# One program for each engine: an attention begun in the one before, and the second part's FFN in another order

### Which function is being tuned?

```python
# x: (4, 1024, 128) float32; 16 heads everywhere
xn = layernorm(x)
# first layer: softmax attention over all 1024 tokens, heads of 8, and a linear layer of FP6-quantized xn
x = x + L0_attn(xn) + L0_ffn(xn)
xn = layernorm(x)
x = x + L1_attn(xn) + L1_ffn(xn)

# L1_attn: heads of 64, a state carried along the sequence
q, k, v = l2norm(silu(xn @ Wq)), l2norm(silu(xn @ Wk)), silu(xn @ Wv)
g, beta, A = sigmoid(xn @ Wf - dt_bias), sigmoid(xn @ Wb), exp(-exp(A_log))
for t in range(T):
    o[t] = (q[t] @ state) * g[t]
    state = A * state + beta[t] * outer(k[t], v[t])
y = (rmsnorm(o) * norm_w * sigmoid(xn @ Wg + bg)) @ Wo

# L1_ffn: six layers, each an attention in windows of 32 and a gated FFN
for i in range(6):
    q, k, v = split(shift_tokens(x) @ Wqkv[i])
    q, k = rotary(l2norm(q) * q_scale[i]), rotary(l2norm(k) * k_scale[i])
    x = local_attention(q, k, v) @ Wo[i] + x
    xn = layernorm(shift_tokens(x)) * ln_g[i] + ln_b[i]
    a, gate = split(xn @ W1[i] + b1[i])
    x = (a * gelu(gate)) @ W2[i] + b2[i] + x
```

### Which lines change?

There is one block. Each engine branches once: VectorE, ScalarE and TensorE ahead of all their work, GpSimd and SyncE after the parts of L0 that both parts share. Every phase function now returns its programs, and these run one after the other in the same branch.

```diff
+        @block.vector
+        def _(dve):
+            def program(plan):
+                l0["dve"](dve, plan)
+                l1["dve"](dve, plan)
+                ffn["dve"](dve, plan)
+                store["dve"](dve, plan)
+            by_plan(dve, keep, program)
```

```diff
 # l1, TensorE
-                for n in range(none + outs):
+                for part in range(2):
+                    l0_pe["values"](last, QUADS - 1, part)
+                l0_pe["turn_xn2"](last - 1)
+                pe.wait_ge(l0["xn2_kept"], last)
+                pe.wait_ge(l0["exp_done"], 2 * HEADS * plan.queries)
+                pe.wait_ge(l0["max_done"], 2 * HEADS * plan.queries)
+                for n in range(last):
                     mm = pe.matmul(PD[:, 1, n * HEADS:n * HEADS + HEADS], XN[:, n, :], wb[:], start=True, stop=True)
                 mm.then_inc(s["b_ready"], 1)
                 for n in range(none):
                     project(n, n, 1, None, "k_ready", ("k_kept", n - 1) if n else None)
+                    if n == 0:
+                        turn_back()                      # turn_o(last), turn_out(last)
+                        pe.wait_ge(s["b_kept"], 1)
                     if n > 1:
                         accumulate(n - 2)
-                    project(n, n, 2, None, "v_ready", ("v_kept", n - 1) if n else None, bank=PA)
+                    project(n, n, 2, None, "v_ready", ("v_kept", n - 1) if n else None, bank=PD)
+                    if n == 0:
+                        l0_pe["project"](last)
...
+                    if n == 1:
+                        last_inputs()                    # turn_xn2(last), its beta
 # l1, VectorE
+                l0_dve["divide"](last, l0_ch)
+                for x in (St, zeros):
+                    dve.memset(x[:], 0.0).then_inc(s["st_zeroed"], 1)
+                l0_dve["residual"](last, l0_ch)
+                for step in range(4):
+                    l0_dve["norm2"](last, l0_ch, step)
```

The FFN phase's waits on L1 take the place of the barrier. Its `second_part` has new orders on TensorE, VectorE, ScalarE and GpSimd. VectorE's, in full:

```diff
                 def second_part(n):
-                    if real(n + 1) and (n + 1 == 0 or steps[n + 1][0] > steps[n + 1 - 1][0]):
-                        tables(n + 1)
-                    if whole(n + 1):
-                        rotate_q(n + 1, 0)
-                    if whole(n - 2):
-                        norm_x(n - 2)
-                    if whole(n + 1):
-                        rotate_q(n + 1, 1)
-                    if real(n + 1):
-                        rotate_k(n + 1, 0)
-                    if whole(n + 1):
-                        norm_q(n + 1)
-                    if real(n + 1):
-                        norm_k(n + 1)
-                    if real(n + 1) or whole(n - 2):
-                        roots_floor(sums(plan, n + 1, n - 2))
-                        roots_shift(sums(plan, n + 1, n - 2))
-                        roots_guess(sums(plan, n + 1, n - 2))
-                    if whole(n):
-                        maxima(n, 0)
-                        maxima(n, 1)
-                    if real(n + 1) or whole(n - 2):
-                        roots_done(n + 1 + 1)
-                    if whole(n - 2):
-                        normalize_x(n - 2)
                     if real(n + 1):
                         rotate_k(n + 1, 1)
                     if whole(n):
-                        add_up(n, 0)
-                        add_up(n, 1)
-                        invert(n)
                         divide(n, 0)
+                    if whole(n - 1):
+                        output(n - 1)
+                    if real(n + 1) or whole(n - 2):
+                        roots_done(n + 1 + 1)
                     if whole(n + 1):
                         scale_q(n + 1)
                     if whole(n - 2):
                         gated(n - 2)
                     if whole(n):
                         divide(n, 1)
-                    if whole(n - 1):
-                        output(n - 1)
                     if whole(n - 2):
                         add(n - 2)
                     if real(n + 1):
                         scale_k(n + 1)
+                    if real(n + 2) and (n + 2 == 0 or steps[n + 2][0] > steps[n + 2 - 1][0]):
+                        tables(n + 2)
+                    if whole(n + 2):
+                        rotate_q(n + 2, 0)
+                    if whole(n - 1):
+                        norm_x(n - 1)
+                    if whole(n + 2):
+                        rotate_q(n + 2, 1)
+                    if real(n + 2):
+                        rotate_k(n + 2, 0)
+                    if whole(n + 2):
+                        norm_q(n + 2)
+                    if real(n + 2):
+                        norm_k(n + 2)
+                    if real(n + 2) or whole(n - 1):
+                        roots_floor(sums(plan, n + 2, n - 1))
+                        roots_shift(sums(plan, n + 2, n - 1))
+                        roots_guess(sums(plan, n + 2, n - 1))
+                    if whole(n + 1):
+                        maxima(n + 1, 0)
+                        maxima(n + 1, 1)
+                        add_up(n + 1, 0)
+                    if real(n + 2) or whole(n - 1):
+                        roots_done(n + 2 + 1)
+                    if whole(n - 1):
+                        normalize_x(n - 1)
+                    if whole(n + 1):
+                        add_up(n + 1, 1)
+                        invert(n + 1)
```

The store turns each tile straight from XA as soon as its last FFN step is done, without ScalarE's copies:

```diff
-                        act.activation(tile[halfrows(half), k, :], placed(XA, half, t - plan.first), ACT.Copy)\
-                           .then_inc(copied, 1)
...
-                    pe.wait_ge(copied, 2 * k + 2)
-                    pe.transpose(turned[:, k, 0:P], tile[:, k, :], ident[:]).then_inc(ready, 1)
+                    pe.wait_ge(f["xa_kept"], plan.before[plan.steps.index((DEPTH - 1, t, True))] + 1)
+                    if k > 1:
+                        pe.wait_ge(added, k - 1)
+                    for half in (0, 1):
+                        r = halfrows(half)
+                        mm = pe.transpose(place(k)[:, half], placed(XA, half, t - plan.first), ident[r, r])
+                    mm.then_inc(ready, 1)
```

More of the change, by code:

```diff
@@ L319, in l0_phase @@
                  "out_kept", "y_ready", "y_used", "xn2_ready", "xn2_turned", "xn2_kept", "xa_set"]
-        s = {n: sem("l0_" + n) for n in names}
-        block = ctx.enter_context(nc.Block())
+        s = keep["l0"] = {n: sem("l0_" + n) for n in names}
         def in_turn(k):
@@ L352, in l0_phase, with l0_pool @@
         W_TURN = NT - 2
-        @block.gpsimd
-        def _(pool):
+        def l0_pool(pool, then):
             for m in (ident, identb):
@@ L410, in follow, with l0_act @@
                             .then_inc(s["xa_set"], 1)
-            by_plan(pool, keep, follow)
-        @block.scalar
-        def _(act):
+            then(follow)
+        def l0_act(act, plan):
             def keep_w():
@@ L532, in follow, with l0_pe @@
                     tile(i, last)
[L533 to L541, removed]
+            keep["l0_act"] = {"keep_o": keep_o, "keep_out": keep_out, "keep_xn2": keep_xn2}
+            follow(plan)
+        def l0_pe(pe, plan):
             pe.wait_ge(s["ident_set"], 2)
@@ L717, in follow @@
                     tile(i, last)
[L718 to L728, removed]
+            keep["l0_pe"] = {"values": values, "turn_o": turn_o, "turn_out": turn_out, "project": project,
+                             "turn_xn2": turn_xn2}
+            follow(plan)
         def statistics(dve, ch, tiles):
@@ L889, in follow @@
                     tile(i, last)
[L890 to L896, removed]
+                reached[plan.first] = ch.n
+            reached = {}
+            keep["l0_dve"] = {"divide": divide, "residual": residual, "norm2": norm2, "ch": ch, "reached": reached}
+            follow(plan)
+        return {"sp": l0_sp, "pool": l0_pool, "act": l0_act, "pe": l0_pe, "dve": l0_dve}
 def l1_attn_phase(nc, io, keep):
@@ L980, in follow, with l1_act @@
                                        ALU.mult).then_inc(s["gw_ready"], 1)
[L982 to L986, removed]
+            follow(plan)
+        def l1_act(act, plan):
+            l0_act = keep["l0_act"]
             def follow(plan):
                 none, outs, _ = counts(plan)
+                last = plan.queries - 1
                 def keep(n, dst, ready, kept, func, bank=PB):
@@ L1009, in keep_qkv @@
                     keep(m, qs, "q_ready", "q_kept", ACT.Silu)
+                    if n == 0:
+                        l0_act["keep_out"](last)
                     if m > 0:
@@ L1021, in keep_qkv @@
                     square(n, ks, "k_kept", sqb, "sqk")
+                    if n == 0:
+                        l0_act["keep_xn2"](last)
                     if n > 0:
@@ L1051, in follow @@
                 keep_qkv(0)
+                act.wait_ge(s["b_ready"], 2)
+                act.activation(bt[:, last], PA[:, 0, 0:HEADS], ACT.Sigmoid).then_inc(s["b_kept"], 1)
                 gates(0)
@@ L1064, in follow, with l1_pe @@
```

(166 more changed lines are left out.)

185 lines of the change are left out of this document (87 added, 98 removed).

### What does the profiler show before the change?

How to read it: one execution, slowest core, us unless ns; L and a number is a source line. 1 busy time by engine, 2 the same in 40 slices (tenths; PEclk the granted TensorE clock), 3 DMA queues, 4 the chain that set the end, 5 groups by cost and what they waited for, 6 DMA issues and landing times. The chain is left out here.

```text
span 1066.8 us, 24922 instructions; the slowest of 8 cores (1045.6 to 1066.8 us)
## 1 busy us (share of the span) xinstructions
PE 841.2 (79%) x9825; PEld 567.3 (53%) x9825; DVE 847.0 (79%) x1791; ACT 611.7 (57%) x1123; POOL 337.0 (32%) x610
## 2 busy tenths in 40 slices
PE   1658888778859888456889898778889898989874
PEld 0314655555644566224656666545566566656663
DVE  6979888889436686665998999778899999989962
ACT  1655776777826652143566666556566676666651
POOL 7068810000002321255323332342333234323410
PEclk9999999999979998677999999989999999999995
DMA  5500000000000000211131153025212511522110
GB/s 165 150 2 1 3 2 2 2 3 2 3 3 1 1 2 1 92 51 40 44 77 42 40 141 76 5 52 142 66 41 82 132 47 41 145 64 51 41 41 8
DMA packets 35253, 50.74 MB, mean 48 GB/s; under 512 B 6960, under 2 KB 19502, under 8 KB 34350
## 3 DMA queue, kind: packets, MB, share of 16 engines
q1 hardware_dynamic: 28358, 38.46, 14.2%
q10 hardware_dynamic: 6760, 10.48, 3.1%
HBM read 21.45 MB, written 0.20 MB: 20 GB/s over the span
## 5 line engine op out<-in xcount | busy, mean ns | idle before, releaser
L1706 PE MATMUL PR<-Wqkv,XA 128*128 128x512 f32 x320 | 181.6, 652 | 39.1 <-ACT sqa L1540 15.2
L819 DVE TENSOR_REDUCE mxh<-pS 128x1 f32<-128x512 f32 x256 | 159.1, 684 | 20.1 <-PE pS L610 15.7
L513 ACT ACTIVATE PT<-pE 128x512 f32<-128x512 f32 x256 | 135.2, 608 | 35.5 <-PE pE L623 34.6
L1458 POOL TENSOR_TENSOR qc<-qc,t2q 128x512 f32<-128x512 f32 x52 | 65.1, 1273 | 232.7 <-DVE t2q L1949 226.7
L623 PE MATMUL pE<-qTe,kT 64*128 64x128 bf16 x1024 | 83.6, 223 | 7.7 <-ACT PT L513 7.1
L1706 PEld LDWEIGHTS PR<-Wqkv,XA 128*128 128x128 f32 x320 | 51.1, 200 | 63.3 <-issue 59.6
L1458 POOL TENSOR_TENSOR kc<-kc,t2k 128x512 f32<-128x512 f32 x54 | 69.1, 1299 | 45.8 <-DVE t2k L1949 45.7
L635 PE MATMUL pO<-PT,Vaug 128*9 128x128 f32 x2048 | 69.0, 278 | 0.0
L1570 ACT ACTIVATE kT<-PS 64x512 f32<-64x512 f32 x108 | 63.9, 592 | 8.8 <-PE PS L1722 5.9
L1777 PE MATMUL PO<-V,TP 128*32 128x128 f32 x1664 | 57.1, 278 | 14.8 <-POOL V L1492 10.8
L610 PE MATMUL pS<-kT,qTm 64*128 64x512 bf16 x128 | 48.2, 440 | 22.4 <-DVE mxh L819 16.8
(11 more groups left out here) (297 smaller groups left out, 2034.2 us busy)
## 6 DMA issues: line engine op xcount, KB each, us to landing
V<-V SPq DMA_DIRECT2D x156, 128.0 KB, 2.4
V<-V SPq DMA_DIRECT2D x104, 64.0 KB, 2.1
Wqkv<-in_L_ffn_Wqkv ACTq DMA_DIRECT2D x4, 1536.0 KB, 6.8
Wqkv<-in_L_ffn_Wqkv SPq DMA_DIRECT2D x2, 1536.0 KB, 9.0
Wo<-in_L_ffn_Wo ACTq DMA_DIRECT2D x4, 512.0 KB, 10.8
W<-in_L_ffn_W ACTq DMA_DIRECT2D x4, 341.0 KB
Wo<-in_L_ffn_Wo SPq DMA_DIRECT2D x2, 512.0 KB, 9.9
W<-in_L_ffn_W SPq DMA_DIRECT2D x2, 341.0 KB
```

The costliest lines, as they stand in the source:

```text
L513: act.activation(PT[:, (n * HEADS + h) % RING, 4 * part:4 * part + 4], pE[:, e % BANKS], ACT.Exp, scale=SCALE0).then_inc(s["exp_done"], 1)
L819: dve.tensor_reduce(mxh[:, h, a:a + 1], pS[:, j % BANKS, :], AX_X, ALU.max).then_inc(s["max_done"], 1)
L1458: ins = pool.tensor_tensor(dst, dst, halves(t2[:])[:, :, e, :], ALU.add)
L1706: pe.matmul(PR[:, h, :], tile(XA, n), Wqkv[:, l % 2, c:c + 512], start=True, stop=True)\
```

### How long did it take before?

| | us |
|---|---|
| time, median of 3 (lowest to highest) | 1067.38 (1066.66 to 1069.44) |
| the profiled execution's own time | 1068.64 |
| its span, core 3 | 1066.8 |
| spans of the even cores | 1045.6 to 1047.8 |
| spans of the odd cores | 1064.2 to 1066.8 |
| busy in core 3: PE, DVE, ACT, POOL | 841.2, 847.0, 611.7, 337.0 |
| busy in core 3 from 470 to 1050 us (580 us): PE, DVE, ACT, POOL | 493.9, 496.0, 349.3, 205.1 |

### What was predicted before the run?

The prediction took the odd cores (1064 to 1067 us) to bound the kernel, the even ones ending near 1046. About -16 us on both parts and -15 from the odd cores' FFN order gave 1036 us, range 1026 to 1053.

### Faster or slower?

The edit saved 2.9% of the run time.

The changed kernel takes 1036.74 us (median of 4; 1034.61 to 1038.53) against 1067.88 us in the same comparison: a ratio of 0.9707, 95% interval 0.9684 to 0.973. That is 31 us less, with 1036 forecast.

What follows compares the result with a forecast made beforehand.

Steps and rivals of the forecast that it cites:

- The seam into the second attention: Between first and second attention, both parts: projections issued ahead of the last tile's tail let VectorE's sum start about 12 us sooner.
- The FFN's start: Entry into the FFN, both parts: loses a block end and a branch, 1 to 2 us less.
- The store: After the last FFN addition, both parts: straight turns need about 1 us instead of 4.1 us, 3 less.
- The branch ahead of all work: At the kernel's beginning, both parts: choosing the branch there may cost 1 us.
- The new FFN order: Odd cores' FFN steps: moved sum and addition fill VectorE's waits, at most 30 us, half expected: about -15 us.
- The first wait: VectorE on odd cores, 26.1 us ahead of the normalization for GpSimd's roots: a 0.68 us sum of exponents now stands ahead.
- The second: VectorE on odd cores, 16.2 us ahead of the gated product for TensorE: the 0.57 us residual addition now stands ahead.
- The way to the other side: Some 24 FFN steps: moved sum and turns expose ScalarE or TensorE 1.3 us each, +31 against -16, 1082 us; slower 0.08.

### Why was the prediction right in its sum, and where it was not in its terms?

What set the time. The prediction said that the odd cores set it and that both parts had to become shorter. That holds: core 7 went from 1066.5 to 1035.2 us and core 0 from 1046.3 to 1031.4 us, and with the old order of FFN steps put back alone the odd cores end near 1050 us, the even ones near 1028, and the kernel took 1053.7 us. The main cause of the outcome is two things of like size: the odd cores' new FFN order, 18.3 us on core 7 (613.5 to 595.2 us; 612.8 with the old order put back), and the seams between phases, 13 us net there. On the three other odd cores a third thing came on top: their first attention's last row maximum ended 3.2 to 4.7 us earlier.

The seam into the second attention. Forecast: 12 us less, since the projections need only tile 0 and can go ahead of the last tile's tail. The stretch from the first attention's last row maximum to the second's first sum of squares fell from 52.1 to 39.9 us on core 7: 12.2. Of the mechanism the prediction named one half. With the tail done first again, in the one block, the stretch is 45.7 us; so about 6 us are the block's end and the second branch, where TensorE had stood idle for 5.98 us, and about 6 the interleaving. By an estimate, over half of the latter is TensorE's clock (the last section). The prediction overlooked that 1.5 to 3.6 us come back later in the second attention on the odd cores (2.0 on core 7).

The FFN's start, forecast at 1 to 2 us: 0.2 us on core 7. VectorE's idle time after the last addition was already 1.5 us, and its 4.5 us clearing of kT follows in both. On core 0 it is 2.7 us. The store, forecast at 3 us: 2.9.

The branch ahead of all work was forecast to cost 1 us, for which no row was given. Its sign was wrong on three of the four odd cores. From the first use of the biases to the first row maximum the odd cores took 53.3 to 53.7 us before and 47.7 after; TensorE's idle time around the branch in the middle, 5.5 to 5.8 us, fell to 1.2, though no run moved the branch alone. The stretch of the row maxima behind it took 1.0 to 2.9 us more, and on core 7, where the biases came into use 3.4 us later than before in this execution, nothing was left of the gain.

Taken together, all but the FFN's order was forecast to give 16 us. On cores 1, 3, 5 and 7 the spans fell by 17, 17, 12 and 13 us apart from the FFN phase. The sum came near although the second attention's loss and the branch's gain were both missing from it, with opposite signs; that is partly luck.

The new FFN order. Forecast: at most 30 us of VectorE's waits (26.1 ahead of the normalization, 16.2 ahead of the gated product) can be filled some 24 times each, by a sum of exponents and a residual addition, and half of that, 15 us, would be gained. Measured: 18.3 us. This is the term whose reasoning failed, in three points:

- The two totals were read as if a like wait stood in each of 24 steps. On core 3 before, the normalization waited 0.78 to 0.80 us in 21 of 26 steps, and 9.1 of its 26.1 us were three long waits (3.42, 2.85 and 2.83 us), which stand unchanged on core 7 after. The gated product waited in 5 of 26 steps only. More than half of its 16.2 us stood in the last two steps (the drain, when no further tile follows), as the first two lines show. An ordinary step has no wait there, as the lines of one step of core 1 before and after show (den the moved sum of exponents, xn the normalization, H the gated product, XB the residual addition, XA the FFN's addition; an idle time stands in brackets):

```profile
1044.18 0.86 DVE L2047 SCALAR_TENSOR_TENSOR H<-PF,ffn_cols,G 128x128 f32<-128x128 f32 x3 [4.70 <-PE PF L1803]
...
1057.50 0.86 DVE L2047 SCALAR_TENSOR_TENSOR H<-PF,ffn_cols,G 128x128 f32<-128x128 f32 x3 [5.45 <-PE PF L1803]
```

```profile
817.15 0.29 DVE L2009 TENSOR_SCALAR xn<-xm,rr 128x128 f32<-128x128 f32 x1 [0.79 <-POOLq L1483]
...
822.28 0.85 DVE L2047 SCALAR_TENSOR_TENSOR H<-PF,ffn_cols,G 128x128 f32<-128x128 f32 x3
...
823.76 0.58 DVE L2040 TENSOR_TENSOR XB<-PM,XA 64x128 f32<-64x128 f32 x2
824.38 0.72 DVE L2057 SCALAR_TENSOR_TENSOR XA<-PF,ffn_cols,XB 64x128 f32<-64x128 f32 x2
```

```profile
786.29 0.67 DVE L2063 TENSOR_REDUCE den<-E 128x8 f32<-128x512 f32 x1
787.16 0.29 DVE L2049 TENSOR_SCALAR xn<-xm,rr 128x128 f32<-128x128 f32 x1 [0.20 <-POOLq L1522]
...
790.17 0.58 DVE L2080 TENSOR_TENSOR XB<-PM,XA 64x128 f32<-64x128 f32 x2
...
792.18 0.86 DVE L2087 SCALAR_TENSOR_TENSOR H<-PF,ffn_cols,G 128x128 f32<-128x128 f32 x3
...
794.07 0.72 DVE L2097 SCALAR_TENSOR_TENSOR XA<-PF,ffn_cols,XB 64x128 f32<-64x128 f32 x2 [0.43 <-PE PF L1859]
```

- The first wait behaved as forecast, and better: the sum of exponents ahead of the roots took it from 0.79 to 0.20 us in an ordinary step, in layers 1 to 4 (17 steps of core 7) from 15.7 to 6.3 us, and did not come to wait for its exponentials, which was the reason to halve the term. With that one sum put back behind the roots the wait was 15.7 us again and the kernel took 1048.5 us, 10 us more. The second gave nothing: in layers 1 to 4 the gated product gained 2.7 us, and the FFN's addition behind it lost 5.4. By the order of the rows, the residual addition used to stand between these two and now stands ahead of both, where an ordinary step had nothing to fill.
- Nearly half of the gain, 8.3 of 18.3 us, was not in the prediction at all. The new order has GpSimd clear V2, a buffer of values, ahead of the sums of step 1, not behind most of them, and so VectorE's first division no longer waits 9.47 us for TensorE's first products with V2. The first layer fell from 109.0 to 100.7 us. In the old order, with only that clearing moved, it is 99.8 us, and the kernel took 1044.3 us instead of 1053.7. The wait of 9.5 us stood in the timeline before; its cause, one row on GpSimd, was not looked up.

So the FFN term was near by errors against each other: a steady gain of 10 us instead of 15, and 8 us at the start instead of none. (Against the old order in the same one block it is 8 and 10 us.) Its size was luck.

The way to the other side was that moved sums and turns expose ScalarE or TensorE for 1.3 us in each step. A trace of it is there, 0.3 us a step ahead of the FFN's addition (5.4 us in 17 steps), which stays with the sum put back; it is less than what the sum saves.

### What carries over to other kernels?

Look at a wait in single steps before its total is multiplied by their number: one row of a line's idle time holds start, steady state and drain, here a wait of 0.79 us in most steps and one that most steps did not have at all. An order that fills steady waits leaves the drain as it is. A single idle interval of 9 us in a pipeline's first steps is worth looking up to its end: here one clearing of a buffer, set ahead of some sums on the same engine, was worth 0.8%. Where an engine waits for a chain on another, put work with ready inputs of about the wait's length right in front of the wait.

### What did the runs show of the hardware?

TensorE's clock is a part of what the last tile's tail costs when it stands alone. On core 7 before, the granted clock fell from 1.00 to 0.50, its lower level of 1.2 GHz, while TensorE waited 4.01 us for the last tile's normalization, ahead of the block's end (the mean from 304 to 310 us is 0.76). It was still 0.50 from 316 to 322 us, and the first four passes of projections took 3.78 us. It is not the block's end that brings this about: with the tail done first in the one block, where the betas wait only 0.37 us, the clock was 0.50 as well and the passes took 3.76 us (core 5). With the tail laid among the projections it was 1.00 there, 2.4 GHz, and they took 1.96 us. Betas and passes together took 6.9 us with the tail first and 3.7 with it laid among the projections, so by an estimate from these rows 3.2 us of the interleaving's 6 are the clock's. The rows are core 7 before (four), core 5 with the tail first, and core 7 after (columns: the stretch, its length, then busy time of PE, weight loads, DVE, ACT and POOL; the granted clock is the third figure from the end):

```profile
296.00:304.00 8.00, 5.87 (x162) 4.76 (x153) 3.33 (x17) 2.83 (x6) 0.57 (x2) 1.00 0.01 4
304.00:310.00 6.00, 1.45 (x7) 0.78 (x7) 3.37 (x17) 0.45 (x2) 0.00 (x0) 0.76 0.00 0
310.00:316.00 6.00, 0.06 (x1) 0.00 (x0) 1.17 (x2) 1.56 (x2) 0.57 (x2) 0.50 0.02 5
316.00:322.00 6.00, 5.96 (x20) 4.45 (x21) 0.00 (x0) 1.56 (x2) 0.00 (x0) 0.50 0.02 4
```

```profile
304.00:310.00 6.00, 3.90 (x16) 3.61 (x17) 1.43 (x8) 1.79 (x3) 0.57 (x2) 0.50 0.00 0
```

```profile
304.00:310.00 6.00, 5.33 (x22) 2.78 (x21) 1.96 (x5) 5.00 (x9) 0.00 (x0) 1.00 0.00 0
```

The Trainium skill's page "TensorE: Matmul & The Clock Gate" (section "What's actually happening") has these two levels, the lower one after idle time; the trace agrees. The clock differs between cores at this place: core 5 after had 0.78 from 304 to 310 us, and there the stretch from the last row maximum to the first sum of squares is 42.8 us, not 39.9.

A branch in the middle of the work cost the odd cores more than the even ones. TensorE stood idle for 5.78 us ahead of the first scores on core 7 before, 2.15 us on core 0, and 1.16 us on both after, without a branch at this place (core 7 before and after; no run moved the branch alone):

```profile
65.98 1.03 PE L610 MATMUL pS<-kT,qTm 64*128 64x512 bf16 x3 [5.78 <-issue]
```

```profile
64.76 1.01 PE L601 MATMUL pS<-kT,qTm 64*128 64x512 bf16 x3 [1.16 <-issue]
```

The Trainium skill's page "Runtime: NRT & Kernel Launch" (section "Instruction fetch mechanics") says that a taken branch to code outside what is fetched waits for a fetch; the odd cores' programs stand behind the even ones', so the rows agree with it, though no run here took the fetch apart. Moved to the beginning, the branch costs less, though VectorE starts later (at 7.20 us instead of 0.93 on core 7, at 3.10 on core 0): its first tile's work has to wait for the biases anyway. These arrive at different times: VectorE used them at 12.40 us on core 3 and at 17.64 us on core 7 after, 5 us apart.

GpSimd's and VectorE's work disturb each other. GpSimd's key sums take 1.29 us each in layers 1 to 4 before. After, where VectorE's scaling of q, with two operands in SBUF, falls upon them, they take 1.74: in one step two took 3.48 us instead of 2.49, around a scaling of 1.37 us. Before, the scaling began 0.5 us ahead of the end of the second sum, and took 1.60 us itself. The scaling of k, which meets no sum in these steps, takes 1.23. The Trainium skill's page "SBUF — State Buffer" (section "Who interferes with whom") says that such a VectorE instruction contends with a GpSimd instruction that reads SBUF, for a shared pair of ports that one of them holds at a time. The lengthened rows on both sides agree with it: the two sums and the scaling after are together 1.1 us longer than undisturbed ones, near the length of one scaling.
